# Order of work in the joint attention and routing stage of a two-layer model

**Profiler page.** How to read it: one execution, slowest core, us unless ns; L and a number is a source line. 1 busy time by engine, 2 the same in 40 slices (tenths; PEclk the granted TensorE clock), 3 DMA queues, 4 the chain that set the end, 5 groups by cost and what they waited for, 6 DMA issues and landing times. The chain is left out here.

```text
span 1349.3 us, 26388 instructions
## 1 busy us (share of the span) xinstructions
PE 1164.9 (86%) x8336; PEld 945.3 (70%) x8336; DVE 935.1 (69%) x3368; ACT 832.4 (62%) x1979; POOL 666.8 (49%) x1153
## 2 busy tenths in 40 slices
PE   5999999999999999999999858988988985878782
PEld 3887887777777677777777636766766765878782
DVE  4778777777666767676767448888888874655552
ACT  3677676464656666666666528777777863544541
POOL 4777772312124455555554424566566533454454
PEclk9999999999999999999999869999999997898996
DMA  4443423413111211111111132443343323454441
GB/s 151 159 144 112 160 88 121 134 57 108 62 61 36 47 37 44 40 43 41 42 42 42 18 101 85 134 149 115 128 150 123 130 89 137 142 175 158 161 154 39
DMA packets 131721, 133.67 MB, mean 99 GB/s; under 512 B 17654, under 2 KB 110685, under 8 KB 131600
## 3 DMA queue, kind: packets, MB, share of 16 engines
q1 hardware_dynamic: 116176, 103.25, 24.2%
q0 software_dynamic: 14848, 26.77, 6.9%
q10 hardware_dynamic: 576, 2.15, 0.4%
HBM read 67.89 MB, written 62.13 MB: 96 GB/s over the span
## 5 line engine op out<-in xcount | busy, mean ns | idle before, releaser
L1098 DVE TENSOR_REDUCE nmx<-ps 128x2 f32<-128x512 f32 x128 | 82.4, 686 | 85.0 <-PE ps L610 82.9
L840 ACT ACTIVATE pr<-ps,nmx 128x256 f32<-128x256 f32 x256 | 117.9, 474 | 28.4 <-DVE nmx L1098 28.4
L828 ACT ACTIVATE big<-ps,BHS 128x256 f32<-128x256 f32 x256 | 107.2, 470 | 45.6 <-PE ps L588 44.7
L598 PE MATMUL ps<-W,big 128*128 128x128 f32 x1024 | 131.1, 281 | 0.0
L588 PE MATMUL ps<-big,W 128*128 128x256 f32 x512 | 129.9, 399 | 1.3 <-ACT big L833 1.3
L598 PEld LDWEIGHTS ps<-W,big 128*128 128x128 f32 x1024 | 119.4, 192 | 14.2 <-ACT big L828 10.3
L2217 POOL DMA_INDIRECT out<-X,io x96 | 96.4, 1004 | 32.6 <-issue 32.6
L588 PEld LDWEIGHTS ps<-big,W 128*128 128x128 f32 x512 | 95.9, 197 | 19.4 <-ACT big L833 7.9
L420 POOL DMA_INDIRECT ffn<-big,si x64 | 94.0, 1469 | 17.7 <-issue 17.7
L2131 ACT ACTIVATE pr<-ps 128x256 f32<-128x256 f32 x96 | 36.6, 382 | 96.7 <-PE ps L2058 60.1
L379 POOL TENSOR_TENSOR big<-big,EPS 128x2 f32<-128x2 f32 x32 | 8.9, 278 | 165.3 <-DVE big L1134 165.2
(11 more groups left out here) (307 smaller groups left out, 3326.0 us busy)
## 6 DMA issues: line engine op xcount, KB each, us to landing
srt<-big SPq DMA_DIRECT2D x16, 1584.0 KB, 6.1
X<-srt SPq DMA_DIRECT2D x24, 800.0 KB
big<-we SPq DMA_DIRECT2D x16, 768.0 KB, 7.1
big<-we SPq DMA_DIRECT2D x16, 384.0 KB, 3.3
X<-srt SPq DMA_DIRECT2D x24, 256.0 KB
big<-x SPq DMA_DIRECT2D x32, 128.0 KB, 2.6
xw<-X SPq DMA_DIRECT2D x32, 128.0 KB, 2.0
ffn<-big SPq DMA_DIRECT2D x32, 128.0 KB, 2.1
```

Of the source, the lines that this page charges most:

```text
L598: last = pe.matmul(pb[4 + g][:, t * C:(t + 1) * C], hT[:, g, f, t * P:(t + 1) * P], W0[:, lf, 1024 + f * C:1024 + (f + 1) * C], start=(f = ...
L828: act.activation(hT[:, g, f, :], pb[2 * g + half][:, f % 2 * S:(f % 2 + 1) * S], ACT.Silu, bias=BHS[:, lf, f:f + 1], scale=GELU).then_inc( ...
L840: last = act.activation(pr[:, g, h, t, :], pb[2 * g + h][:, t * S:(t + 1) * S], ACT.Exp, bias=nmx[:, g, h * TPU + t:h * TPU + t + 1], accu ...
L1098: last = dve.tensor_reduce(nmx[:, g, h * TPU:(h + 1) * TPU], pb[2 * g + h].rearrange("p (t k) -> p t k", t=TPU), X_AXIS, ALU.max, negate=True)
```

**Starting point.**

| what | value |
|---|---|
| time, median of 3 runs | 1352.18 us (1350.02 to 1352.63) |
| the profiled execution's own time | 1351.09 us |
| its span in the profile | 1349.3 us |
| busy in the span: PE, DVE, ACT, POOL | 86%, 69%, 62%, 49% |
| busy in 940 to 980 us (joint stage): PE, DVE, ACT, POOL | 34.61, 34.27, 30.92, 24.98 us |
| granted PE clock in that stretch | 1.00 |
| rank products, first and last start | 805.6 and 1102.0 us |
| rank products of two steady steps start at | 943.11 and 963.55 us |

**Computes.**

```
x = x + s * silu(ffn0)                      # the residual of layer 0
xn = layernorm(x)
# linear attention, 16 heads of 8 channels, K = 2
q, ks, vs = xn + xn @ W + b                 # q: 1, ks: 2, vs: 2 sets
q, ks = silu(.) + 0.5, divided by their norm per head
states = einsum('kbhnd,kbhne->kbhde', ks, vs); state = prod(states, axis=0)
out = layernorm(einsum('bhnd,bhde->bhne', q, state)) @ Wo.T + bo
# layer 1's experts
shared = silu(xn @ gate) * (xn @ up) @ down
logits = xn @ gate_w                        # 32 experts, top 1
topk_ids = argmax(logits); scores = sigmoid(max(logits))
sorted_x = (xn * scores)[argsort(topk_ids)]
```

**Patch.**

- PE: `ranks` is no longer ahead of `project(i, m, 1, 6)` but inside it, behind the first tile's products, the last of which now waits for the first unit's values to be read out of bank 6.
- POOL: `residual` goes behind the second placement.
- ACT: the silu of the loaded expert rows (`gate_rows`) goes behind the first turned copy; `gate(i, 0)` goes ahead of `affine` and `shared`.
- DVE: `pages_up` goes ahead of the wait for the roots; `result(k, 1, 7)` goes ahead of `best`.

```diff
 # POOL
                     if k.end:
                         place(k, 0)
-                    if k.rows and k.begin:
-                        residual(k.i + 2, k.m)
                     if k.cont:
                         key(k)
                     if k.end:
                         place(k, 1)
+                    if k.rows and k.begin:
+                        residual(k.i + 2, k.m)
 # PE
-                def project(i, m, g, b):
+                def project(i, m, g, b, first=False, rank=False):
...
                         pe.matmul(pb[2 * g + t], xt, W1[:, 0:4 * C], start=True, stop=False)
                         pe.matmul(pb[2 * g + t][:, 0:3 * C], ONES[:, :], b_parts[:, :], start=False, stop=True)
+                        if rank and t == 0 and not first:
+                            pe.wait_ge(s["v1"], 2 * i + 1)
                         last = pe.matmul(pb[b][:, t * C:(t + 1) * C], xt, W1[:, 4 * C:5 * C], start=True, stop=True)
+                        if rank and t == 0:
+                            ranks(i, m)
...
-                        ranks(i, m)
-                        project(i, m, 1, 6)
+                        project(i, m, 1, 6, first=not k.cont, rank=True)
 # ACT
                         gate(p, 1)
-                    if k.rows:
-                        gate_rows(k, 2)
                     if k.cont:
                         scaled(k)
...
                         turned(i + 1, 1 - m, 0, 7)
+                    if k.rows:
+                        gate_rows(k, 2)
...
                         rooted(i, 1)
                         squared(1)
+                        gate(i, 0)
                     if k.cont:
                         affine(p, 0, 7)
                         shared(k, 1, 6)
                     if k.begin:
-                        gate(i, 0)
                         roots(i)
 # DVE
                     if k.cont:
+                        pages_up(q)
                         dve.wait_ge(s["nrm"], p + 1)
                         dve.tensor_scalar(n2[:, :, :], n2[:, :, :], 1e-6, None, ALU.add)
-                        pages_up(q)
...
                         given(q)
+                    if k.end:
+                        result(k, 1, 7)
                     if k.begin:
                         best(i, m)
                     dve.drain()
-                    if k.end:
-                        result(k, 1, 7)
                     if k.cont:
                         gated(p, 1)
```

**Estimate beforehand.** The loop from POOL to ACT to DVE was to bind the joint stage at about 19.85 us a step, 0.6 us less; 15 steps give 9 us off 1352.2, so 1343.5 us, range 1336 to 1350 us.

**After the run.** Run time stayed within half a per cent, up by 0.49%.

The changed kernel took 1358.50 us, the median of 18 runs (1353.77 to 1363.54), against 1352.02 us before (18 runs, 1349.03 to 1357.02). The ratio is 1.0049, with a 95% interval of 1.0035 to 1.0063: slower by half a per cent. The two profiled executions took 1360.28 us after and 1351.09 us before, which is 9.2 us apart where the medians are 6.5 us apart.

What follows compares the result with a forecast made beforehand.

Steps and rivals of the forecast that it cites:

- The step that failed: Joint stage, DVE: the moved residual may stall operations behind the one-hot by one or two times 1.2 us, mostly hidden.
- the 1.3 us that DVE would no longer wait for PE: Joint stage: the first tile's products, about 1.3 us, go ahead of the ranks, so the DVE-PE loop loses some 1.3 us.
- The strongest way to the other side: Joint stage: the residual starts just before the one-hot, holding it up twice; 0.3 us more a step, 1356 us; slower 0.09.
- The rest of the sum: Joint stage: the whole change saves 0.6 us a step, over 15 steps 9 us off 1352.2 us.
- a chain from POOL to ACT to DVE and back to POOL: Joint stage: POOL works without a gap from the slot numbers, ACT waits for it; this loop binds at about 19.85 us.
- two of its terms: POOL-ACT-DVE loop: 0.39 us of ACT's wait for PE before the shared copy, and about 0.2 us on DVE.
- the one from DVE to PE through the one-hot: Joint stage: PE idles 1.23 us for the one-hot; this loop loses some 1.3 us and the subtraction's stall, so doesn't bind.

**Why the prediction was wrong.**

The forecast was 1343.5 us, faster, with a range of 1336 to 1350 us; measured were 1358.5 us, slower by 0.49%.

**The main cause** is the new place of POOL's residual, two operations on 128x512 elements of 1.27 us each. In these traces each DVE operation with two SBUF inputs that met one of them ended only as POOL's operation ended. In the kernel before, this hit one such operation, a 128x32 subtraction, in the eight steps that run in a program loop: 1.26 us in place of 0.18. In the changed kernel it hits two, the routing's count operation (`moved`, 1.98 in place of 0.18 us, by POOL's multiplication) and the one-hot that PE waits for (1.30 in place of 0.29 us, by its addition). The net loss is 1.80 + 1.01 - 1.08 = 1.7 us a step, against 1.1 us that the rest of the change gains; that would leave 0.6 us, and the trace shows 0.47 us more a step (20.87 against 20.40 us). Two steps in which PE's clock fell come on top. With the residual alone moved, the kernel took 1.0315 of the time before; with all of the change kept but the residual's move (and the move of ACT's silu of loaded rows, which went back with it) it took 0.9918.

**The step that failed** was where the stall falls. The forecast saw that the residual would meet vector operations with two SBUF inputs, but put them behind the one-hot, in the 1.3 us that DVE would no longer wait for PE. It gave no margin for that, and the rows of before leave almost none:

```profile
961.99 0.18 POOL L1406 COPY rb<-CST 128x4 f32 x1
962.65 0.18 DVE L1847 SCALAR_TENSOR_TENSOR W<-mx_need,W 128x32 f32<-128x32 f32 x1
963.11 0.29 DVE L1815 TENSOR_TENSOR mx_oh<-W,CST 128x128 bf16<-128x128 f32 x1
963.85 0.98 POOL L1418 DMA_INDIRECT srt<-W,ix  x1 [0.30 <-issue]
```

The second placement, from 961.99 to 964.83 us, takes 2.84 us. Put ahead of the residual, which began at 959.27 us, it sends the residual to about 962.11 us. DVE, freed of the subtraction's 1.08 us, comes to the count operation at 961.57 us and to the one-hot at 962.03 us, 0.5 and 0.1 us ahead of the residual (an estimate from these rows; with the residual alone moved, the count operation was 0.53 us ahead). In the trace after, the count operation begins at 944.24 us, the residual at 944.88 us by its record, and still the count operation is held to the end of the multiplication; the one-hot, behind it, begins at 946.49 us, just after the addition. Both lie ahead of everything that the step needs from DVE: PE was idle 2.08 us for the one-hot (1.23 before), and POOL 1.46 us for the statistics, for which ACT then waited. Nor was there 1.3 us to hide a stall in: in the trace before, DVE's wait for PE behind the one-hot is 0.90 us.

**The strongest way to the other side** was named nearly rightly: the residual's two operations hold up the one-hot twice and the time is 1356 us. What was held is the count operation by the first and the one-hot by the second. That 1356 us is near the 1358.5 measured is in part luck: the forecast had 0.3 us a step, the trace has 0.47 us in the loop, and the falls of the clock were not in it. It got too small a chance: 0.09 for slower.

**The rest of the sum was right in kind and too small.** The forecast was 0.6 us a step for the whole. With the residual and the silu of loaded rows back in their old places, the step in the loop fell from 20.4 to 19.3 us, 1.1 us. The forecast took as the bound a chain from POOL to ACT to DVE and back to POOL, at 19.85 us a step. The chain is there, and two of its terms were too small. Compare the kernel before with the one that has the residual back: POOL's part, from the slot numbers to ACT's first norm, is unchanged (11.12 and 11.11 us). ACT, from that norm to the loading of the table for the square roots, went from 4.52 to 3.75 us: the forecast counted the 0.39 us for which ACT was idle ahead of its copy of the shared expert's output, but the whole stretch shortened by 0.77 us. And DVE went from 2.77 to 2.51 us between the roots and POOL's next placement, 0.26 us where 0.2 was forecast. Together that is the 1.0 us. How the 1.1 us is divided between the rank products' place, ACT's expert gate ahead of its copies and the rest was not tried.

**Both chains of the forecast do exist**, the one from DVE to PE through the one-hot and the one through POOL and ACT, and the stall fed both. With the count operation put ahead of the index search in the changed kernel, PE waited 0.52 in place of 2.08 us for the one-hot, but the step fell by 0.4 us only (0.9976 of the time before), since the statistics of the attention's output, which POOL and then ACT wait for, still came late. With these statistics early as well it fell by another 1.05 us, to 19.4 us, though the residual kept its new place: 0.9896 of the time before.

**A cost that was not in the sum is PE's clock.** In two steps of the changed kernel's loop the granted clock fell from 2.4 to 1.2 GHz behind the idle time for the one-hot, and these steps took 22.40 in place of 20.87 us: 3.1 us in all, a third of the 9.2 us between the two profiled executions. How often the clock fell in the others is not on record. Windows of PE after, around the first of them:

```profile
903.00:905.00 2.00, 0.41 (x15) 1.00 0.00 0
905.00:907.00 2.00, 2.00 (x12) 0.70 0.65 192
907.00:909.00 2.00, 2.00 (x8) 0.50 1.05 199
909.00:911.00 2.00, 2.00 (x14) 0.94 0.83 307
```

With the residual alone moved, PE's idle time was 2.8 us and nearly every step of the loop paid this 1.6 us (23.6 against 22.03 us). Before, at 1.23 us of idle time, none of them did. But the wait for the one-hot is not the whole of it: with the residual back, PE didn't wait for the one-hot at all, its longest wait in the loop was 1.55 us for ACT's normalized rows, and the clock fell in two steps there too, at 1.3 us each. So how much of the 3.1 us is to be put down to the residual's place is not shown, nor what decides in which step the clock falls.

The account closes for the stage: between the first and the last one-hot there were 296.3 us before and 304.8 us after, 8.5 us more. The eight steps in the loop give 8 x 0.47 = 3.8 us and the clock 3.1 us. The unrolled steps (those outside the program loop) give the other 1.7 us: four of them with a residual took 20.0 in place of 19.3 us (the subtraction was hardly held there before, so the move had less to win back), and the last, which has no residual, took 18.0 in place of 19.2 us.

**What to carry to other kernels.**

Before a POOL operation of a microsecond is moved, list the DVE operations with two SBUF inputs, and the casts, within a microsecond of both its old and its new place: one of the 0.18 us kind can cost as much as the POOL operation lasts and more (1.80 us here), and what it costs depends on who waits for the operations behind it. A forecast should not rest on a DVE operation slipping in just ahead of such an operation of POOL: 0.64 us of lead was not enough here. Before a long operation is moved back, short ones that nobody needs late, or those that read PSUM, can be drawn ahead of it.

**What the runs showed of the hardware.**

- POOL's 1.27 us operations on SBUF held DVE operations with two SBUF inputs until they ended: a subtraction (0.18 to 1.26 us), the count operation (0.18 to 1.98 us), the one-hot (0.29 to 1.30 us) and the product behind it (0.28 to 1.36 us). In the kernel before, an operation with one input in PSUM took 0.29 us and the index search 0.19 us while the residual's addition ran. The Trainium skill, "SBUF — State Buffer", section "SBUF: two separate sides", says the same: DVE and GpSimd share a port pair as an exclusive lock, which a DVE operation with two SBUF inputs takes against a GpSimd operation that reads SBUF, and the loser is blocked for the whole instruction. The trace agrees. The page also says that whichever starts first gets the pair; by the recorded starts the trace does not agree with that, which is the third point.
- Two SBUF inputs are not the only mark of an operation that is held. The cast of the index reads one SBUF tensor, and where it met the residual's multiplication it took 1.71 us in place of 0.17, and the operations with an input in PSUM right behind it ended only with it (in four unrolled steps with the count operation early, in two with the statistics early too). In the first step of the stage in the kernel before, it took 0.48 us and ended with the multiplication.
- The count operation was held although it began 0.64 us ahead of the recorded start of POOL's multiplication; with the residual alone moved it began 0.53 us ahead (958.33 and 958.86 us) and took 1.86 us. The same operation, put ahead of the index search and over 2 us ahead of the residual, ran in 0.18 us beside a placement transfer. A cast that began 0.40 us ahead of the multiplication took 1.71 us in one kernel and 0.37 us in another. So the recorded start of a POOL operation is not the moment from which it blocks. The Trainium skill, "Perfetto Trace Analysis", section "GPSIMD Engine Instruction", says that the profiler's start of a GpSimd instruction is the time at which its first core issues the read, behind earlier steps of the instruction, and that such spans are unreliable. That would fit; what blocks DVE in those 0.6 us was not isolated.
- PE's clock fell behind 2.1 us of idle time in two of eight steps, behind 2.8 us in nearly all, and behind 1.23 us in none; with the residual back it fell in two steps, the longest idle time there being 1.55 us, for ACT's normalized rows. With the count operation early, with or without the statistics, it fell in none of the loop's steps, the longest wait being 1.03 us. Each fall lasted some 3 us and cost 1.3 to 1.6 us.
